# x turned by VectorE in 32x32 blocks, router product on 32x64 array tiles, rounds of eight tiles

## What was changed

VectorE turns tiles 8 to 63 in 32x32 blocks, from x_sb to xT_sb, two tiles and half of the columns in one instruction. A block stays in the 32 partitions it came from, so the router weights are copied by DMA to each of the four groups of 32 partitions (rT4), and the product runs on 32x64 array tiles: each group of 32 partitions, which holds its own rows of x, has its own bank of p_ps, and even and odd blocks of columns sum up in the two column halves, which GpSimd adds after z has been transposed back. Tiles 0 to 7 are still transposed by TensorE, in two batches of four. Groups have eight tiles; the shares are transposed by TensorE with ScalarE copying them out; the mixing matrices are made in 32x64 array tiles in two batches; x_sb has 26 slots; the banks of the last tiles rotate over out_ps and p_ps; the last two tiles are stored in halves. Helper buffers share memory with out_sb.

```diff
-GT = 4
+OT = 4
+GT = 8
-SLOTS = 4 * GT
+SLOTS = 26
+UNITS = [(0, HG), (HG, HG)] + [(GT * g, GT) for g in range(1, NG)]
...
+            for b in range(NQ):
+                for q in range(NQ):
+                    sp.dma_start(rT4[Q * q:Q * q + Q, b].rearrange("p c e -> p (c e)"),
+                                 rT_sb[Q * b:Q * b + Q].rearrange("p c e -> p (c e)")).then_inc(rT4_loaded, 16)
...
+                if start >= GT:
+                    pool.wait_ge(z_halves_kept, start // GT)
+                    pool.tensor_tensor(z_sb, z_sb, z_halves[:, :, 1, :], ALU.add).then_inc(z_kept, 1)
...
+            def turn_pair(g, half, pair):
+                j, t = FIRST[g] + 2 * pair, 2 * pair
+                if pair == 0 and g >= 2:
+                    dve.wait_ge((half_done, zp_done)[half], g - 1 + 2 * half)
...
+                last = nc.vector.transpose(xT_sb[:, half, :, t:t + 2, :].rearrange("p c t r -> p t c r"),
+                                           x_sb[:, j % SLOTS:j % SLOTS + 2, H // 2 * half:H // 2 * (half + 1)].rearrange("p t (c r) -> p t c r", r=Q))
...
+            for g in range(1, NG):
+                begin(g + 1)
+                softmax(g + 1)
+                if g + 2 < NG:
+                    turn(g + 2, 0)
+                    turn(g + 2, 1)
...
+            def make_half(g, half, part=slice(0, HB // 4)):
+                pe.wait_ge(xT_ready[half], g)
...
+                for m in range(HB // 4)[part]:
+                    for q in range(NQ):
+                        for s in range(2):
+                            block_of_h = HB // 2 * half + 2 * m + s
+                            last = nc.tensor.matmul(p_ps[NE * s:NE * s + NE, BANK * q:BANK * q + Q * GT],
+                                                    rT4[Q * q:Q * q + Q, block_of_h % NQ, block_of_h // NQ, :],
+                                                    xT_sb[Q * q:Q * q + Q, half, 2 * m + s].rearrange("p t r -> p (t r)"),
+                                                    start=(half == 0 and m == 0), stop=(half == 1 and m == HB // 4 - 1),
+                                                    tile_position=(Q * q, NE * s))
...
+            def make_sT(g):
+                pe.wait_ge(shares_ready, g + 2)
+                for t in range(GT):
+                    last = nc.tensor.transpose(sT_bank(g)[:, P * t:P * t + P], shares[:, t:t + 2, :].rearrange("p t e -> p (t e)"), ident[:])
...
+            for g in range(3, NG - 1):
+                make_half(g, 0)
+                out_pair(g - 2, 2)
+                make_half(g, 1)
+                out_pair(g - 2, 3)
+                pe.wait_ge(zp_kept, g + 2)
+                make_sT(g - 1)
+                make_z(g)
+                out_pair(g - 1, 0)
+                make_logits(g + 1)
+                out_pair(g - 1, 1)
```

More of the change, by code:

```diff
@@ L18 @@
 NJ = B // PAIR
-GT = 4
+OT = 4
+GT = 8
 NG = NJ // GT
+FIRST = [GT * g for g in range(NG)]
+HB = H // Q
 HC = H // P
@@ L97, in adaln_ffn_kernel @@
[L97 to L101, removed]
+        w2_sb = sb("w2_sb", [D, K])
+        att_shifted, att_exp = sb("att_shifted", [B, K]), sb("att_exp", [B, K])
+        att_max, att_total, att_inv = sb("att_max", [B, 1]), sb("att_total", [B, 1]), sb("att_inv", [B, 1])
+        cond_sb, condT_sb, w0_sb, w1_sb, h1T_sb, h2T_sb, wide = [out_sb[:, 0, P * n:P * n + P] for n in range(7)]
@@ new lines, in adaln_ffn_kernel @@
+        condT_ps, h1_ps = out_ps[0][:, 0:B], out_ps[0][:, BANK:BANK + B]
+        h2_ps, att_ps = out_ps[1][:, 0:B], out_ps[1][:, BANK:BANK + K]
+        attT_ps, rT_ps = out_ps[0][:, 0:B], p_ps[:, 0:BANK]
+        terms_ps = p_ps[:, 3 * BANK + P * PAIR:3 * BANK + P * PAIR + 3 * NE].rearrange("p (f e) -> p f e", f=3)
+        first_zp_ps = [p_ps[:, 3 * BANK + P * PAIR * b:3 * BANK + P * PAIR * (b + 1)] for b in range(2)]
+        first_z_ps = [out_ps[1][:, P * PAIR * b:P * PAIR * (b + 1)] for b in range(2)]
@@ L148, in _ @@
[L148 to L152, removed]
-                load_x(j)
-            for p in range(PAIR):
-                sp.dma_start(experts_sb[C * p:C * p + C, :], expert_bias).then_inc(experts_loaded, 16)
-            for j in range(2 * GT, SLOTS):
-                load_x(j)
+            sp.dma_start(cond_sb, cond).then_inc(cond_loaded, 16)
@@ new lines, in _ @@
+            sp.dma_start(w0_sb, w0).then_inc(net_loaded[0], 16)
+            sp.dma_start(router_sb, router).then_inc(router_loaded, 16)
+            for j in range(PAIR):
+                load_x(j)
+            for q in range(NQ):
+                sp.dma_start(w_rows[Q * q:Q * q + Q].rearrange("p f i -> p (f i)"),
+                             w_koi.rearrange("k (s q f) i -> q (k s) (f i)", s=OS, q=NQ)[q]).then_inc(mats_loaded, 16)
+            sp.dma_start(bias_rows, bias_k.unsqueeze(1).to_broadcast([K, OS, C])).then_inc(mats_loaded, 16)
@@ L168, in _ @@
+                if j % PAIR == PAIR - 1:
+                    for k in range(j - PAIR + 1, j + 1):
+                        if k + SLOTS < NJ:
+                            sp.wait_ge(out_done, k + 1)
+                            load_x(k + SLOTS)
+            for k in range(OT):
+                sp.wait_ge(stored[k], 16 * (NJ // OT) + (16 if k >= OT - PAIR else 0))
         @block.gpsimd
@@ L182, in _ @@
[L182 to L194, removed]
+            pool.wait_ge(small_kept, 1)
@@ new lines, in keep_pair, with keep_mats @@
+            def keep_pair(g, pair):
+                keep_out(FIRST[g] + 2 * pair)
+                keep_out(FIRST[g] + 2 * pair + 1)
+            def keep_mats(tiles, first, h, done, kept):
+                act.wait_ge(done, 1)
+                nc.scalar.activation(aT_all[:, tiles, :].rearrange("p j (s f) -> p f s j", s=OS)[:, 2 * GS * h:2 * GS * (h + 1)],
+                                     out_ps[h][:].rearrange("p (f s j) -> p f s j", s=OS, j=EARLY)[:, :, :, tiles.start - first:tiles.stop - first],
+                                     ACT.Copy).then_inc(kept, 1)
@@ L262, in _ @@
-            keep_out(NJ - 1)
+            for j in range(3):
+                keep_first(j)
+            for h in range(HH):
+                keep_mats(slice(0, GT), 0, h, early_done, early_kept)
+            nc.scalar.activation(row_terms[:].rearrange("p (f e) -> p f e", e=NE), terms_ps, ACT.Copy).then_inc(small_kept, 1)
+            keep_first(3)
+            keep_first(4)
+            for h in range(HH):
+                keep_mats(slice(GT, EARLY), 0, h, early_done, early_kept)
+            keep_first_zp(0)
@@ new lines, in _ @@
+            keep_first(5)
+            keep_first_z(0)
+            keep_first(6)
+            keep_first(7)
+            exponentials(0)
+            for h in range(HH):
+                keep_mats(slice(EARLY, NJ), EARLY, h, late_done, late_kept)
+            keep_first_zp(1)
+            keep_first_sT(0)
+            keep_first_z(1)
+            keep_pair(0, 0)
+            exponentials(1)
+            keep_pair(0, 1)
+            keep_first_sT(1)
+            keep_zp(1)
+            keep_pair(0, 2)
@@ new lines, in _ @@
+            keep_z(1)
+            keep_pair(0, 3)
+            exponentials(2)
+            keep_zp(2)
+            keep_sT(1, 0)
+            keep_sT(1, 1)
+            keep_z(2)
+            keep_pair(1, 0)
+            keep_pair(1, 1)
+            exponentials(3)
+            for g in range(3, NG - 1):
+                keep_pair(g - 2, 2)
+                keep_zp(g)
+                keep_out(FIRST[g - 1] - 2)
+                keep_sT(g - 1, 0)
+                keep_out(FIRST[g - 1] - 1)
+                keep_sT(g - 1, 1)
+                keep_z(g)
+                keep_pair(g - 1, 0)
+                exponentials(g + 1)
+                keep_pair(g - 1, 1)
@@ L264, in _ @@
+            keep_zp(NG - 1)
+            keep_pair(NG - 3, 2)
+            keep_z(NG - 1)
+            keep_sT(NG - 2, 0)
+            keep_sT(NG - 2, 1)
+            keep_pair(NG - 3, 3)
+            exponentials(NG)
+            keep_pair(NG - 2, 0)
+            keep_pair(NG - 2, 1)
+            keep_pair(NG - 2, 2)
+            keep_sT(NG - 1, 0)
+            keep_sT(NG - 1, 1)
+            keep_pair(NG - 2, 3)
+            for pair in range(4):
+                keep_pair(NG - 1, pair)
         @block.vector
@@ L272, in _, with turn, keep_first @@
+            def turn(g, half):
+                for pair in range(GT // 2):
+                    turn_pair(g, half, pair)
+            def keep_first(j):
+                dve.wait_ge(first_done, 2 * j + 1)
+                into, bank = first_half(j, 0)
+                nc.vector.tensor_copy(into, bank).then_inc(first_kept[0], 1)
             dve.wait_ge(consts_set, 2)
@@ new lines, in _ @@
+            nc.vector.tensor_tensor(att_diag, attT_ps.rearrange("r (j a) -> r a j", a=PAIR).unsqueeze(2).to_broadcast([P, PAIR, OS, NJ]),
+                                    own_slice[:].unsqueeze(1).unsqueeze(3).to_broadcast([P, PAIR, OS, NJ]), ALU.mult).then_inc(diag_ready, 1)
```

(236 more changed lines are left out.)

498 lines of the change are left out of this document (241 added, 257 removed).

## The program it belongs to

```python
# x (128, 64, 1024), cond (128, 128); K = 8 mixing matrices, 64 experts, all float32
h = gelu(cond @ W0 + b0); h = gelu(h @ W1 + b1)
att = softmax(h @ W2 + b2)                       # (128, 8)
agg_w = einsum('bk,koi->boi', att, weight)       # a 64x64 matrix per batch item
y = einsum('boi,bih->boh', agg_w, x) + (att @ bias_k)[:, :, None]
flat = y.reshape(8192, 1024)
scores = softmax(flat @ router_weight.T + router_bias)     # 64 experts
topk_w, topk_idx = top_k(scores, 8)
w_dense = topk_w scattered to its 64 columns
out = x + (flat * topk_w.sum(-1) + w_dense @ expert_bias)
```

## Where the time went without the edit

| | before |
|---|---|
| time, median of three | 293.1 us |
| time of the profiled execution | 293.15 us |
| its span in the profile | 291.2 us |
| TensorE busy (matmul) | 273.4 us, 94% |
| VectorE busy | 128.3 us, 44% |
| ScalarE busy | 169.1 us, 58% |
| GpSimd busy | 25.1 us, 9% |
| moved by DMA | 68.82 MB, mean 236 GB/s |
| chain that ended last | TensorE 90%: out_ps L419 32%, xT_ps L373 22%, z_ps L383 20% |

### Its profile

How to read it: one execution, slowest core, us unless ns; L and a number is a source line. 1 busy time by engine, 2 the same in 40 slices (tenths; PEclk the granted TensorE clock), 3 DMA queues, 4 the chain that set the end, 5 groups by cost and what they waited for, 6 DMA issues and landing times.

```text
span 291.2 us, 5989 instructions
## 1 busy us (share of the span) xinstructions
PE 273.4 (94%) x2372; PEld 145.2 (50%) x2372; DVE 128.3 (44%) x581; ACT 169.1 (58%) x252; POOL 25.1 (9%) x43
## 2 busy tenths in 40 slices
PE   2798789999999999999999999999999999999793
PEld 1646655454546455545555554555554554544120
DVE  2433273618180726445271807173543618182800
ACT  3454526476585747474756757474747476573633
POOL 4001101010010101010100101010101010010000
PEclk9999979999999999999999999999999999999979
DMA  4999402959595958778595859585886944232635
GB/s 92 317 360 389 178 0 86 328 190 336 207 313 190 329 196 311 268 262 307 204 322 211 317 204 337 183 330 222 295 284 231 333 161 201 89 144 106 258 132 230
DMA packets 20011, 68.82 MB, mean 236 GB/s; under 512 B 2944, under 2 KB 3328, under 8 KB 19984
## 3 DMA queue, kind: packets, MB, share of 16 engines
q1 hardware_dynamic: 19824, 68.14, 65.3%
q0 software_dynamic: 160, 0.30, 0.3%
HBM read 34.87 MB, written 33.55 MB: 235 GB/s over the span
## 4 chain that ended last, share of the span: by engine, by line
PE 90%; DVE 2%; DMA 2%; ACT 2%; SPq 1%; issue 1%; DVEq 0%; ACTq 0%
PE out_ps L419 32%; PE xT_ps L373 22%; PE z_ps L383 20%; PE out_ps L421 6%; PE logit_ps L402 3%; PE out_ps L455 3%; DMA rb_sb<-n_L_ffn_router_bias_dram 2%; PE z_ps L390 1%; ACT xT_sb L202 1%; ACT out_sb L212 1%; PE out_ps L423 1%; DVE sharesT L361 1%; PE out_ps L425 1%; PE z_ps L446 0%; PE z_ps L460 0%
## 5 line engine op out<-in xcount | busy, mean ns | idle before, releaser
L419 PE MATMUL out_ps<-x_sb,aT_own 64*64 64x512 f32 x256 | 124.6, 606 | 2.5 <-DVE sharesT L361 1.9
L423 PE MATMUL out_ps<-experts_sb,sharesT 64*64 64x512 f32 x256 | 125.3, 609 | 0.0
L421 PE MATMUL out_ps<-experts_sb,sharesT 64*64 64x512 f32 x256 | 125.3, 609 | 0.0
L425 PE MATMUL out_ps<-x_sb,aT_own 64*64 64x512 f32 x256 | 124.6, 606 | 0.0
L212 ACT ACTIVATE out_sb<-out_ps,out_bias,w_sum 128x1024 f32<-128x1024 f32 x64 | 77.1, 1205 | 41.3 <-PE out_ps L425 41.2
L373 PEld LDWEIGHTS xT_ps<-ident,x_sb 128*128 128x128 f32 x512 | 56.3, 143 | 44.4 <-issue 43.0
L202 ACT ACTIVATE xT_sb<-xT_ps 128x512 f32<-128x512 f32 x128 | 69.5, 594 | 13.1 <-PE xT_ps L373 9.5
L373 PE MATMUL xT_ps<-ident,x_sb 128*128 128x128 f32 x512 | 71.4, 284 | 2.8 <-ACT xT_sb L202 1.5
L383 PE MATMUL z_ps<-xT_sb,rT_sb 128*64 128x256 f32 x512 | 60.5, 390 | 1.6 <-ACT xT_sb L202 1.6
L322 DVE TENSOR_TENSOR logits<-logit_ps,logit_bias 128x256 f32<-128x256 f32 x16 | 6.8, 425 | 112.4 <-PE logit_ps L402 112.4
L383 PEld LDWEIGHTS z_ps<-xT_sb,rT_sb 128*64 128x64 f32 x512 | 36.6, 140 | 30.0 <-issue 12.7
(11 more groups left out here) (68 smaller groups left out, 141.5 us busy)
## 6 DMA issues: line engine op xcount, KB each, us to landing
x_sb<-in_x_dram SPq DMA_DIRECT2D x64, 512.0 KB, 5.1
out_dram<-out_sb SPq DMA_DIRECT2D x64, 512.0 KB, 3.8
experts_sb<-n_L_ffn_expert_bias_dram SPq DMA_DIRECT2D x2, 256.0 KB, 13.2
w_rows<-in_L_cond_weight_dram POOLq DMA_DIRECT2D x2, 128.0 KB, 4.5
router_sb<-L_ffn_router_weight_dram SPq DMA_DIRECT2D x1, 256.0 KB, 6.5
w_sb<-in_L_cond_W_dram SPq DMA_DIRECT2D x2, 64.0 KB, 1.9
cond_sb<-in_cond_dram SPq DMA_DIRECT2D x1, 64.0 KB, 1.8
b_sb<-in_L_cond_b_dram SPq DMA_DIRECT2D x2, 0.5 KB, 2.2
```

The source lines that it names most:

```text
L419: nc.tensor.matmul(out_ps[j % 2][low, to_a], aT_own[low, parity, k, :], x_sb[low, s, to_a], start=first, stop=last)
L421: nc.tensor.matmul(out_ps[j % 2][low, to_b], sharesT[high, parity, k, :], experts_sb[high, to_b], start=first, stop=last)
L423: nc.tensor.matmul(out_ps[j % 2][high, to_a], sharesT[low, parity, k, :], experts_sb[low, to_a], start=first, stop=last)
L425: done = nc.tensor.matmul(out_ps[j % 2][high, to_b], aT_own[high, parity, k, :], x_sb[high, s, to_b], start=first, stop=last)
```

## Expected

TensorE's work was taken to bound the kernel: 293 - 61 (transposes removed) + 13 (transposes added) = 245 us; some 5 us back from start and last stores, against about 0.5 us of handovers in each of seven rounds, made 243 us, range 232 to 258.

## On the chip

The edit saved 16.4% of the run time.

The changed kernel takes 244.9 us (median of four runs, three of them from 242.8 to 245.4). The ratio to the kernel before is 0.836, with a 95% interval of 0.827 to 0.845: faster by about 48 us. The forecast was 243 us.

What follows compares the result with a forecast made beforehand.

Steps and rivals of the forecast that it cites:

- TensorE's work sets the time: Middle of the kernel, 36 to 250 us: TensorE busy 213.1 of 214 us, so its work sets the time there.
- The term of 61 us: Transposes of x for 56 tiles leave TensorE: 56 x 1.09 = 61 us, all on the path.
- the added 96 transposes: On TensorE: 64 transposes of shares and 32 more of z at 0.14 us each add 13 us.
- The router product on eight 32x64 array tiles costs no more per tile: Router product: 16 rounds of eight matmuls for eight tiles, each round staying near 0.46 us.
- The guess from four array tiles: Router product: since four array tiles start 0.01 us apart, eight were taken to run at once too.
- The danger named for the other side: Router product: only four 32-row tiles at once, or weight loads line up; adds 51 us, about 298 us; slower given 0.03.
- 0.5 us in each of seven rounds: Handovers in a round (zp and z to ScalarE, then GpSimd, then logits) take about 0.5 us in each of seven.
- The 3.2 us forecast per tile in the middle: Steady middle of the changed kernel: 3.2 us per tile, given with the total of 243 us.
- VectorE has room: VectorE: turning at 1.13 us per tile plus 1.2 of other work, 2.4 us and some waiting, under 3.2 per tile.
- The start: Start and end: cheaper start (mixing matrices in 32x64 tiles) and split last stores give some 5 us back.

## Review

### Why the prediction was right

The time of 244.9 us against a forecast of 243 us rests on the right mechanism; that it came within 2 us is luck, since two errors of size, 11 us each, cancelled.

- **TensorE's work sets the time: right, and the main cause.** With the 448 transposes of 128x128 put back on TensorE and everything else of the change kept, the kernel took 286.7 us, against 243.0 us for the changed kernel on the same chip and 290.7 us for the kernel before. So 43 of the 48 us gained are the transposes that left TensorE. A round of eight tiles grew from 24.50 to 31.64 us with them, which is the 7.13 us that they take.
- **The term of 61 us for taking the transposes of 56 tiles off TensorE: too large, it is 50.** It took 1.09 us for eight transposes from a row of the timeline. That is the time until the last one has ended. The next work starts before: in the kernel before the eight began at 153.50 and the following matmul at 154.42 us, 0.92 us later. The other three sets of eight in that round of four tiles were followed after 1.02 us, as the second pair of rows here shows:

```profile
153.50 1.09 PE L373 MATMUL xT_ps<-ident,x_sb 128*128 128x128 f32 x8
154.42 0.38 PE L390 MATMUL z_ps<-ident,zT_sb 128*128 128x128 f32 x2
...
156.61 1.09 PE L373 MATMUL xT_ps<-ident,x_sb 128*128 128x128 f32 x8
157.63 0.62 PE L402 MATMUL logit_ps<-z_sb,aT_all 64*64 64x64 f32 x13
```

  Put back on the changed kernel, 64 in a row took 7.13 us, 0.111 us each, 0.89 per tile. The price of work here is the distance of starts, and the two starts stood in the same view. The same error made the added 96 transposes (64 of the shares, 32 of z) 13 us instead of 11.
- **The router product on eight 32x64 array tiles costs no more per tile: right.** 128 instructions took 3.71 us for half of eight tiles' columns, where 32 instructions took 3.67 us for all columns of four tiles. The guess from four array tiles that start 0.01 us apart held for eight. The Trainium skill, "TensorEngine Tiling (Array Packing)", section "Available Configurations", lists eight tiles of 32x64; the trace agrees, as eight of them did together in 3.71 us what two 128x64 tiles did in 3.67. With the matmuls reordered so that one column half followed the other, the same instructions were busy 86.7 us instead of 53.3, and the kernel took 272.2 us. The danger named for the other side (only four at a time, at a price of 51 us) cost 29 us in that kernel, where about 0.8 us of each half still ran on both column halves: it was still faster than before.
- **What the forecast lacked: fewer changes of work.** Before, TensorE needed 15.88 us for four tiles. Its parts, by the distance of starts, are 6.9 for the output product, 3.7 for the transposes of x (four times 0.92), 3.6 for the router product, 0.3 for z and 0.5 for the logits, 15.0 together, which leaves 0.9 us between them, 0.22 per tile. After, 24.50 us for eight tiles hold 13.8 + 7.3 + 0.9 (shares) + 1.0 (z) + 0.9 (logits) = 23.9, which leaves 0.6, 0.08 per tile. By these sums, an estimate, the changes of work cost 8 us less over 56 tiles, where the forecast charged 3.5 us more (0.5 us in each of seven rounds). These 11 us made good the 11 us too much in the first term. That the larger rounds are the reason is argued from these sums; no run changed the size of the rounds alone. In the kernel before with six of the eight transposes per tile left out and its small pieces kept, the saving was 31 us of the possible 40. The 3.2 us forecast per tile in the middle (3.06 measured) is not the sum of the forecast's own terms either: two turns of two passes, 1.68, a quarter of the router product, 0.92, the added transposes, 0.20, and the handovers, 0.06, make 2.9. They leave out the logits, the transposes of z that were there before, and most of the time between pieces.
- **VectorE has room: right.** Turning was put at 1.13 us per tile and measures 65.2 / 56 = 1.16. It was priced by comparing a turn of 128 elements with a reduction of 256, 0.92 ns for each further element; between turns alone it is 1.02 ns. With three quarters of it left out from tile 16 on, the round stayed at 24.49 us, and the runs took 240.5 and 241.3 us against 243.0. The Trainium skill, "Vector Engine (DVE) Microarchitecture Reference", section "3.8 The reshape front-end and per-opcode configuration", says that the 32x32 reorder array keeps up one element per cycle and lane. The 1.02 ns for each further element, between the turns of 128 and of 1024 elements, fit a steady rate; two lengths do not show more, and no row gives VectorE's clock.
- **The start: about 5 us back forecast, for the start and the split last stores; about 6 found at the start alone, and not as thought.** The first output matmul starts at 35.7 us instead of 44.5. Then TensorE waits and runs slowly, and four tiles are done at 45.4, which at full pace (1.72 us each) would correspond to a start at 38.5 us, an estimate. No run separates the cheaper mixing matrices or the split stores.
- **Not forecast: lost time between the rounds.** The steady rate (51 us over 56 tiles) and the start (6 us) would make 57 us, and the spans differ by 50 (291.2 and 241.0). In the changed kernel 3.6 us of TensorE's idle time have no releaser (gaps of 1.07, 1.39, 0.89 and 0.24 us), and one round of eight tiles took 27.12 us instead of 24.50. The rest is not assigned.

### What to carry to other kernels

Price TensorE's work by the distance from its start to the next start, not by the busy time of its group; the error grows with the number of short groups. If one engine is busy for nearly its whole span, look for layout work on it that another engine can do in a different shape, and check whether the consumer can run in that shape at the same rate: here the 32x32 turn fitted four row groups of the array, and eight small matmuls together cost what two large ones did. Larger rounds may be worth something by themselves, since changes of work on the bottleneck engine left gaps here (0.22 us per tile before, 0.08 after).

### What the runs showed of the hardware

**After a wait of 3.21 us TensorE came back at half the clock.** In the start of the changed kernel (timeline first, then busy time by stretch, the granted clock third from the right):

```profile
35.73 0.64 PE L660 MATMUL out_ps<-x_sb,aT_own 64*64 64x512 f32 x1 [0.39 <-DMA experts_sb<-n_L_ffn_expert_bias_dram]
...
40.03 1.08 PE L660 MATMUL out_ps<-x_sb,aT_own 64*64 64x512 f32 x1 [3.21 <-DVE scores L462]
40.91 1.05 PE L660 MATMUL out_ps<-x_sb,aT_own 64*64 64x512 f32 x1
...
45.36 3.72 PE L559 MATMUL p_ps<-xT_sb,rT 32*64 32x256 f32 x113
```

```profile
36.00:42.00 6.00, 2.79 (x20) 0.85 (x16) 2.73 (x4) 0.00 (x0) 1.96 (x2) 0.76 0.84 294
42.00:48.00 6.00, 6.00 (x106) 2.72 (x107) 5.09 (x11) 2.71 (x3) 0.36 (x1) 0.67 1.01 393
```

After the wait the passes start 0.85 us apart instead of 0.43, until about 45 us. The granted clock is 0.50 in each us from 40 to 45, the lower of the two levels (1.2 against 2.4 GHz). Six passes at that distance cost 2.5 us. What TensorE waited for was VectorE's first step of the second batch's softmax, which stands in VectorE's program behind turning tiles 10 to 13, and VectorE sat 5.18 us idle until tiles 12 and 13 had landed (DVE L409 at 38.33). So the order of VectorE's program passed the wait for a load on to TensorE. No run moved that step.

**Gaps with no releaser among short instructions.** In the product on array tiles the changed kernel shows idle time put down to "issue": 

```profile
50.15 0.69 PE L559 MATMUL p_ps<-xT_sb,rT 32*64 32x256 f32 x15 [1.07 <-issue]
...
78.21 1.12 PE L559 MATMUL p_ps<-xT_sb,rT 32*64 32x256 f32 x31 [1.39 <-issue]
```

The first comes after 113 and the second after 225 such matmuls that were issued 28 ns apart (3.64 us for 128); a third, 0.89 us before 144.26, comes a few passes behind 128 of them. With 64 transposes of 0.111 us ahead of each round's product, or with the product stretched to 49 ns per matmul, these gaps are gone. Those kernels' rounds are 50 and 37 us longer in sum, but their spans only 44 and 29.5, and the vanished gaps are a part of the difference. VectorE's turned tiles are not the reason for the second: with three quarters of the turning left out it stayed, 1.66 us before 76.14, though the one near 50 us did not show. The gaps fit an instruction supply that falls behind such a rate: the profile's queue of kind "instruction" moved 27 packets of 16 KB, and one of them ran between 47.5 and 48.0, one between 75.5 and 76.0 and one between 141.5 and 142.0 us, each some 2 to 3 us before such a gap ended. Other packets, at 54 and 88 us, were followed by no gap. Nothing here changed the supply, and the cause stays open.
